# Two expert sums in memory instead of one, layer 1 in one matmul, and a loop of steps written out

### Which function is being tuned?

```python
logits = jnp.einsum('bsd,de->bse', x, gate_weight)            # x: normalised tokens, 2304 an image
affinity = jax.nn.softmax(logits, axis=-1).transpose(0, 2, 1)
gating, index = jax.lax.top_k(affinity, k)                    # each of 16 experts picks k = 288 tokens
x_in = jnp.take_along_axis(x[:, None, :, :], index[..., None], axis=2)
h = jax.nn.gelu(jnp.einsum('bekd,edh->bekh', x_in, w1) + b1[None, :, None, :])
x_e = jnp.einsum('bekh,ehd->bekd', h, w2) + b2[None, :, None, :]
weighted = gating[..., None] * x_e
out = out.at[jnp.arange(Bx)[:, None], idx_flat].add(vals_flat)  # a token can be picked by several experts
t = t + out                                                   # t: the tokens ahead of their norm
```

### Which lines change?

Scatters of even experts (and of even groups of mixed rows) add into one tensor in memory, those of odd ones into a second, each with its own count of what has landed. The second tensor's part for an image is set to zero by a copy from memory to memory at the start of the image's step; the first gets the residual as before. The last stage fetches both, and DVE adds them (`join`) ahead of the turn (`flip`). Turned rows go straight into `PH`, where layer 1's result is written afterwards, so layer 1 is one matmul of 288 columns instead of one of 256 and one of 32. The loop over steps 4 to 13 is written out, and counts are plain numbers. `xm` and `ahead` on DVE state waits more.

```diff
 def landed(img, e):
-    return img * ADDS + (e + 1) * 32 + e // 4 * 16
+    return added(img, e) + 32
...
     m.clear(s)
...
+    join(0)
     flip(0)
...
-    with eng.engine.Fori(2, 7) as i:
-        step(eng, i * 2, 0)
-        step(eng, i * 2 + 1, 1)
-    step(eng, 14, 0)
+    for s in range(3, 15):
+        step(eng, s, s % 2)
...
+            def clear(self, s):
+                sp.wait_ge(S["spare"], 48)
+                sp.sem_inc(S["sp_turn"], 1)
+                sp.dma_start(acc_of[1][s], zero_dram.rearrange("(i p) c -> p i c", p=128)).then_inc(S["cleared"], 16)
...
-                sp.dma_start(FT[n % 2][:], acc_of[s - 3, :, 3 * n:3 * n + 3, :]).then_inc(fetched[n % 2], 16)
+                for part, acc in ((FT, acc_of[0]), (FB, acc_of[1])):
+                    sp.dma_start(part[n % 2][:], acc[s - 3, :, 3 * n:3 * n + 3, :]).then_inc(fetched[n % 2], 16)
...
                 e = (j - 4) % E
-                wait(pool, S["acc_stored"], (img + 1) * 16)
+                to = e % 2
+                wait(pool, S["cleared"] if to else S["acc_stored"], (img + 1) * 16)
                 pool.wait_ge(S["bank6_clear"], k)
-                wait(pool, S["acc_added"], added(img, e))
+                wait(pool, acc_added[to], added(img, e))
...
-                nc.scalar.activation(XG[j % 2][:], bank6[:, 0:2 * FULL], ACT.Copy).then_inc(S["bank6_clear"], 1)
+                nc.scalar.activation(PH[:, j % NH, 0:2 * FULL], bank6[:, 0:2 * FULL], ACT.Copy).then_inc(S["bank6_clear"], 1)
...
             def xm(self, s, par, t):
+                dve.wait_ge(S["out_pe"], done(s, t))
+                wait(dve, S["se_done"], s + 1)
...
             def ahead(self, s, n):
+                wait(dve, S["searched"], self.step_of(s, 3 * n + 1))
...
-                wait(dve, S["acc_added"], landed(img, e - NY))
+                wait(dve, acc_added[e % 2], landed(img, e - NY))
...
+            def join(self, s, n):
+
+                wait(dve, fetched[n % 2], (s - 3) * 96 + (n // 2 + 1) * 32)
+                v.tensor_tensor(FT[n % 2][:], FT[n % 2][:], FB[n % 2][:], ALU.add).then_inc(S["joined"], 1)
...
-                mm(bank7[:, 0:2 * FULL], w1s[:, j, :], XG[j % 2][:], start=True, stop=True)
-                mm(bank7[:, 2 * FULL:CAP], w1s[:, j, :], XM[j // 4 % 2][:, j % 4 * SHORT:(j % 4 + 1) * SHORT],
-                   start=True, stop=True).then_inc(S["bank7_pe"], 1)
+                mm(bank7[:, 0:CAP], w1s[:, j, :], PH[:, j % NH, :], start=True, stop=True).then_inc(S["bank7_pe"], 1)
```

More of the change, by code:

```diff
@@ L45, with added_mixed @@
 MIXED, LISTS = 2 * E, 2 * E + QUADS
-ADDS = 16 * (2 * E + QUADS)
+HALF_ADDS = 16 * (E + QUADS // 2)
 SPARE = B * L
 def added(img, e):
-    return img * ADDS + e * 32 + e // 4 * 16
+    if e < 0:
+        img, e = img - 1, e + E
+    quads_before = (e // 4 + 1 - e % 2) // 2
+    return img * HALF_ADDS + e // 2 * 32 + quads_before * 16
 def landed(img, e):
-    return img * ADDS + (e + 1) * 32 + e // 4 * 16
+    return added(img, e) + 32
+def added_mixed(img, n):
+    if n < 0:
+        img, n = img - 1, n + QUADS
+    return img * HALF_ADDS + (n + 1) * 64 + n // 2 * 16
 DIAG = QD * EG * RD * 2 + RD
@@ L118, in build_program @@
     rows_dram = [nc.dram_tensor(f"rows_dram{i}", (L, RW), F32).ap() for i in range(2)]
-    acc_dram = nc.dram_tensor("acc_dram", (SPARE + 128, C), F32).ap()
+    acc_dram = [nc.dram_tensor(f"acc_dram{i}", (SPARE + 128, C), F32).ap() for i in range(2)]
+    zero_dram = nc.dram_tensor("zero_dram", (L, C), F32).ap()
     slots_dram = nc.dram_tensor("slots_dram", (B, EG * DIAG), F32).ap()
@@ L122, in build_program @@
         psum = keep.enter_context(nc.psum_tensor("psum", [128, 8, 512], F32))
-        whole(nc, keep, psum, x, mats, vecs, fc1, gate, winx, convw, w1, b1, w2, b2, rows_dram, acc_dram, slots_dram, out)
+        whole(nc, keep, psum, x, mats, vecs, fc1, gate, winx, convw, w1, b1, w2, b2, rows_dram, acc_dram, zero_dram, slots_dram, out)
 class Program:
[L128 to L137, removed]
+    n6 = n7 = 0
     def bank6(self):
         self.n6 += 1
-        return self.at6 + self.n6
+        return self.n6
     def bank7(self):
         self.n7 += 1
-        return self.at7 + self.n7
+        return self.n7
     def nothing(self, *args):
@@ L160 @@
     gather = turn_mixed = turned_mixed = turn = turned = layer1 = before = gelu = layer2 = weigh = scatter = nothing
-    fetch = flip = flipped = put = nothing
+    fetch = join = flip = flipped = put = clear = nothing
 IDLE = Program()
@@ L190, in step @@
 def step(eng, s, par, mix=True, last=False, search=True, stream=True, older=True, first=False, fin=True):
-    eng.begin(s)
     m = eng if mix else IDLE
@@ L235, in layer1 @@
             k_first[j] = eng.bank7()
-            eng.layer1(s, j, k_first[j], k_turn[j])
+            eng.layer1(s, j, k_first[j], max(k_turn[j], k_mixed[j // 4]))
     def before(j):
@@ L287, in fetch, with join @@
             eng.fetch(s, n, k_flip[n - 2])
+    def join(n):
+        if fin:
+            eng.join(s, n)
     def flip(n):
@@ L304, in step @@
         gather(1)
+    m.clear(s)
     q.lg_scale(s)
@@ L536, in step @@
     decide(13)
+    join(1)
     flip(1)
@@ L611, in step @@
     f.cen1(nxt, other, 2)
+    join(3)
     flip(3)
@@ L620, in step @@
     before(10)
+    join(2)
     flip(2)
@@ L707, in step @@
     m.x2(s, par, 0)
+    join(4)
     flip(4)
@@ L740, in step @@
     put(4)
+    join(5)
     flip(5)
@@ L760, in image_steps @@
 def image_steps(eng):
-    begin_with = eng.begin
-    begin_with(0)
     first_norm(eng, 0, 0)
@@ L767, in image_steps @@
     step(eng, 2, 0, older=False, first=True, fin=False)
-    step(eng, 3, 1)
-    with eng.engine.Fori(2, 7) as i:
-        step(eng, i * 2, 0)
-        step(eng, i * 2 + 1, 1)
-    step(eng, 14, 0)
+    for s in range(3, 15):
+        step(eng, s, s % 2)
     step(eng, 15, 1, last=True)
@@ L776, in image_steps, with whole @@
     step(eng, 18, 0, mix=False, search=False, stream=False)
-def whole(nc, ctx, psum, x, mats, vecs, fc1, gate, winx, convw, w1, b1, w2, b2, rows_dram, acc_dram, slots_dram, out):
+def whole(nc, ctx, psum, x, mats, vecs, fc1, gate, winx, convw, w1, b1, w2, b2, rows_dram, acc_dram, zero_dram, slots_dram, out):
     def sb(name, shape, dt=F32):
@@ L868, in whole @@
     YM = [sb(f"YM{i}", [128, C]) for i in range(2)]
-    XG = [sb(f"XG{i}", [128, 2 * FULL]) for i in range(2)]
-    XM = [sb(f"XM{i}", [128, 4 * SHORT]) for i in range(2)]
     PH = sb("PH", [128, NH, CAP])
@@ L873, in whole @@
     FT = [sb(f"FT{i}", [128, 3, C]) for i in range(2)]
+    FB = [sb(f"FB{i}", [128, 3, C]) for i in range(2)]
     OT = [sb(f"OT{i}", [128, 3 * 128]) for i in range(2)]
@@ L882, in whole @@
              "bank6_pe bank6_clear bank7_pe bank7_clear "
-             "matched at_match scaled spare pool_turn sp_turn acc_stored rows_stored slots_stored slots_loaded acc_added").split()
+             "matched at_match scaled spare pool_turn sp_turn acc_stored cleared joined rows_stored slots_stored slots_loaded").split()
     S = {n: ctx.enter_context(nc.semaphore("m_" + n)) for n in names}
-    x_loaded, gathered, mixed, fetched, put_done, stacked = (
+    x_loaded, gathered, mixed, fetched, put_done, acc_added, stacked = (
         [ctx.enter_context(nc.semaphore(f"m_{n}{i}")) for i in range(c)]
-        for n, c in (("x_loaded", 2), ("gathered", NG), ("mixed", 2), ("fetched", 2), ("put", 2), ("stacked", TH)))
+        for n, c in (("x_loaded", 2), ("gathered", NG), ("mixed", 2), ("fetched", 2), ("put", 2), ("acc_added", 2),
+                     ("stacked", TH)))
     block = ctx.enter_context(nc.Block())
@@ L893, in whole @@
     rows_of = [rows.rearrange("(i p) c -> p i c", p=128) for rows in rows_dram]
-    acc_of = acc_dram[0:SPARE].rearrange("(b i p) c -> b p i c", b=B, p=128)
+    acc_of = [acc[0:SPARE].rearrange("(b i p) c -> b p i c", b=B, p=128) for acc in acc_dram]
     def interior(par, t):
@@ L911, in _ @@
             sp.dma_start(b2s[row:row + E, :], b2).then_inc(S["consts"], 16)
-        sp.dma_start(acc_dram[SPARE:SPARE + 128], LR[:]).then_inc(S["spare"], 16)
+        for i in range(2):
+            sp.dma_start(acc_dram[i][SPARE:SPARE + 128], LR[:]).then_inc(S["spare"], 16)
+        sp.dma_start(zero_dram.rearrange("(i p) c -> p i c", p=128), LR[:].unsqueeze(1).to_broadcast([128, NT, C])).then_inc(S["spare"], 16)
         sp.dma_start(w1s[:], w1).then_inc(S["weights"], 16)
@@ L936, in store_acc @@
                 sp.sem_inc(S["sp_turn"], 1)
-                sp.dma_start(acc_of[s], XT[:, :, 0:C]).then_inc(S["acc_stored"], 16)
+                sp.dma_start(acc_of[0][s], XT[:, :, 0:C]).then_inc(S["acc_stored"], 16)
             def store_rows(self, s, par):
@@ L952, in store_slots @@
                 wait(sp, S["slots_stored"], s * 16)
-                sp.wait_ge(S["spare"], 16)
+                sp.wait_ge(S["spare"], 48)
                 sp.sem_inc(S["sp_turn"], 1)
@@ L969, in fetch @@
                 if n < 2:
```

(33 more changed lines are left out.)

### Where does the old version spend its time?

How to read it: one execution, slowest core, us unless ns; L and a number is a source line. 1 busy time by engine, 2 the same in 40 slices (tenths; PEclk the granted TensorE clock), 3 DMA queues, 4 the chain that set the end, 5 groups by cost and what they waited for, 6 DMA issues and landing times.

```text
span 2513.6 us, 41808 instructions
## 1 busy us (share of the span) xinstructions
PE 1940.5 (77%) x12104; PEld 1163.7 (46%) x12104; DVE 1762.1 (70%) x4446; ACT 1610.5 (64%) x3141; POOL 1576.9 (63%) x1169
## 2 busy tenths in 40 slices
PE   2787888888887889888888888787888888746551
PEld 1333455554544545455445554444555555534331
DVE  2469796878787787869687878778696868653000
ACT  2455586767767677768676776767686867545220
POOL 0000276858677776768686867777686858676763
PEclk8988999999999999999999999999999999855555
DMA  3130435363546455454646454645546363434332
GB/s 101 48 97 22 116 59 111 79 151 78 122 87 135 87 131 103 109 123 83 150 80 151 82 119 83 141 86 121 111 102 131 79 150 61 85 63 88 54 64 52
DMA packets 275584, 244.85 MB, mean 97 GB/s; under 512 B 46240, under 2 KB 245264, under 8 KB 273040
## 3 DMA queue, kind: packets, MB, share of 16 engines
q0 software_dynamic: 101376, 80.29, 23.3%
q1 hardware_dynamic: 173968, 161.69, 22.4%
HBM read 83.71 MB, written 99.16 MB: 73 GB/s over the span
## 4 chain that ended last, share of the span: by engine, by line
PE 25%; issue 21%; POOL 15%; DMA 14%; DVE 13%; ACT 10%; SPq 2%; POOLq 0%; DVEq 0%; ACTq 0%
POOL acc_dram L1035 8%; DMA acc_dram<-Y,IDA 8%; PE psum L1561 8%; POOL G L1016 5%; DMA GM<-rows_dram,IDX 3%; DVE hots L1437 3%; PE psum L1586 2%; PE psum L1779 2%; DVE DH L1324 2%; PE psum L1671 2%; PE psum L1595 1%; ACT hots L1168 1%; SPq L931 1%; DMA G<-rows_dram,IDX 1%; PE psum L1790 1%
## 5 line engine op out<-in xcount | busy, mean ns | idle before, releaser
L1035 POOL DMA_INDIRECT acc_dram<-Y,IDA x512 | 848.1, 1656 | 375.2 <-DMA acc_dram<-Y,IDA 159.3
L1016 POOL DMA_INDIRECT G<-rows_dram,IDX x512 | 559.4, 1092 | 448.0 <-issue 430.1
L1437 DVE TENSOR_SCALAR_CACHE_REDUCE hots<-A,cand 96x384 f32<-96x384 f32 x720 | 400.8, 604 | 23.0 <-ACT A L1157 16.8
L1548 DVE TENSOR_TENSOR Y<-psum,GT 128x256 f32<-128x256 f32 x256 | 108.0, 422 | 215.1 <-PE psum L1790 156.4
L1561 PE MATMUL psum<-SQ,m_all 128*128 128x384 f32 x576 | 224.5, 514 | 38.1 <-ACT SQ L1074 26.7
L1561 PE MATMUL psum<-U,m_all 128*128 128x384 f32 x576 | 220.6, 513 | 11.5 <-DVE U L1364 5.8
L1202 ACT ACTIVATE PH<-psum,b1s 128x288 f32<-128x288 f32 x256 | 126.4, 494 | 147.7 <-PE psum L1780 143.9
L1779 PE MATMUL psum<-XG,w1s 128*128 128x256 f32 x512 | 188.9, 455 | 26.3 <-ACT PH L1202 10.8
L1177 ACT ACTIVATE XG<-psum 128x256 f32<-128x256 f32 x256 | 97.2, 380 | 152.7 <-PE psum L1773 151.7
L1586 PE MATMUL psum<-stack,wconv 96*32 96x384 f32 x1536 | 159.4, 546 | 30.1 <-DMA stack<-XS 18.6
L1790 PE MATMUL psum<-w2s,PH 128*128 128x128 f32 x1024 | 176.0, 300 | 0.0
(11 more groups left out here) (205 smaller groups left out, 4620.9 us busy)
## 6 DMA issues: line engine op xcount, KB each, us to landing
stack<-XS SPq DMA_DIRECT2D x384, 100.0 KB
rows_dram<-XT SPq DMA_DIRECT2D x16, 1296.0 KB, 7.3
X<-in_x SPq DMA_DIRECT2D x16, 1152.0 KB, 6.2
acc_dram<-XT SPq DMA_DIRECT2D x16, 1152.0 KB
FT<-acc_dram SPq DMA_DIRECT2D x96, 192.0 KB, 3.0
out<-OT SPq DMA_DIRECT2D x96, 192.0 KB
DH<-XS SPq DMA_DIRECT2D x96, 100.0 KB
DU<-XS SPq DMA_DIRECT2D x96, 100.0 KB
```

Of the source, the lines that this page charges most:

```text
L1016: nc.gpsimd.indirect_dma_start(G[e % NG][:, c, :], None, rows_dram[of], bass.IndirectOffsetOnAxis(IDX[of][:, col:col + 1], 0)).then_inc(ga ...
L1035: nc.gpsimd.indirect_dma_start(acc_dram, bass.IndirectOffsetOnAxis(IDA[of][:, col:col + 1], 0), Y[e % NY][:, c, :], None, compute_op=ALU.a ...
L1437: last = v.tensor_scalar((GT1, EQ1, P1)[i], A[:], cand[:, i + 1:i + 2].bitcast(F32), 0.0, ALU.is_ge, ALU.add, accum_out=cnt[:, i:i + 1])
```

### What were the times without the change?

| | before |
|---|---|
| time, median of 3 runs (lowest to highest) | 2516.68 us (2512.17 to 2518.06) |
| span of the profiled execution | 2513.6 us (no other time is given for it) |
| PE busy / DVE busy / ACT busy / POOL busy | 77% / 70% / 64% / 63% |
| POOL scatter, L1035 (x512) / gather, L1016 (x512), mean of one | 1656 ns / 1092 ns |
| POOL's gap between two issues that wait for nothing | 0.30 us |
| DVE multiply into Y, 128x256, L1548, mean of one | 422 ns |
| DMA `rows_dram<-XT`, 1296 KB, issue to landing | 7.3 us |
| DMA engines' mean busy share in steps 3 to 9 | about 0.5 |

### What happened to the run time?

Faster: a run takes 2.6% less time than it did.

The changed kernel takes 2446.66 us (median of 4 runs, 2438.46 to 2462.87) where the one before took 2515.22 us beside it. The ratio is 0.9735, 95% interval 0.9705 to 0.9765. The prediction was 2360 us with a range from 2290 to 2425: the direction was right, but less than half of the gain came. The profiled execution took 2438.46 us, with a span of 2436.7 us.

A forecast was written before the change was run, and what follows sets the result against it. The prediction took POOL and PE to share the bound. From 2517 us it took 130 for 13 steps at 10 us each and 30 at the end, and added 3 on the final path: 2360 us, range 2290 to 2425.

The forecast's parts named there:

- the loop's edge: At the turn of the step loop: 3 us or a little more every second step, giving 2 us a step.
- The scatters' waits, 240 us, nearly go: On POOL: with two sums, waits for earlier adds to land, 15 to 20 us a step, nearly vanish.
- POOL holds PE up by 4 to 7 us a step: On PE: waits for mixed rows, 98.8 us in 24 waits; 4 to 7 us a step expected back.
- Layer 1's second matmul: On PE in layer 1: sparing this matmul, 0.30 us an expert, gives about 4 us a step.
- At the end 30 us: In the last 66 us, some 25 us of POOL time go, with a few more in steps 16 and 17.
- Six joins a step are 3 us of a DVE that has room: On DVE: six added joins, each near 422 ns, cost 3 us a step of an engine with room.
- The way to be slower that I named: Joins stall DVE behind late fetches while clearing copies delay gathers: 5 us a step beyond POOL's gains, 2570 us; slower 0.04.

### Why was the prediction wrong in size?

The main cause of the measured gain is that scatters of odd and even experts no longer wait for each other: with that wait alone put back, and all else of the change kept, the kernel took 2586.4 us, 140 us more than the changed one. The main cause of the missing part is where the joins stand in the order of VectorE (DVE), for which TensorE (PE) waits: with three of the six moved earlier, and nothing else changed, it took 2356.7 us, 90 us less.

That this is 3 us from the forecast of 2360 is in part luck. The 13 steps then lost 136 us against the kernel before, 62 of PE's idle time and 74 of its busy time. The sum had terms for the first, the waits for gathered rows and the loop's edges. For the second it had only the spared matmuls, some 17 us by the start times below; the rest went with a granted clock of 0.99 for 0.95, and the sum had no term for the clock.

- "The scatters' waits, 240 us, nearly go": right. They fell to 37 us. POOL now waits 5.6 us a step for the next image's lists instead.
- "POOL holds PE up by 4 to 7 us a step, and that much comes back": right for these waits. In steps 3 to 15 PE's waits for gathered and mixed rows fell from 32.3 + 67.1 us to 8.1, by 7.0 us a step. The step itself fell by only 3.4 us, as the joins' waits took their place.
- "Layer 1's second matmul gives 4 us a step and the loop's edge 2": mis-sized. From the first matmul's start to that of the next instruction it was 0.65 us with two matmuls and is 0.57 with one, which is 0.08 us an expert and 1.3 a step, as the 0.30 us of the second overlapped its neighbours:

```profile
1367.73 0.68 PE L1779 MATMUL psum<-XG,w1s 128*128 128x256 f32 x2
1368.24 0.30 PE L1780 MATMUL psum<-XM,w1s 128*128 128x32 f32 x2
1368.38 0.31 PE L1693 MATMUL psum<-m_all,X 128*128 128x128 f32 x1
...
1481.81 0.73 PE L1811 MATMUL psum<-PH,w1s 128*128 128x288 f32 x2
1482.38 0.27 PE L1725 MATMUL psum<-m_all,X 128*128 128x128 f32 x1
```

The loop had four edges between its turns, with 11.5 us of idle time in all, and not one in every second of 13 steps. With all but the two sums changed, the time was 0.999 of before [0.9962, 1.0018]: neither gained anything as long as there was one sum. What they give beside two sums was not tried by itself.
- "At the end 30 us": right, 315.7 to 283.6 us is 32 us. With the scatters in one order again the end took 320.0 us, so there the whole gain is theirs.
- "Six joins a step are 3 us of a DVE that has room", put at nothing in the steps: this is the step that failed. The price is right (0.54 us each) and DVE did have room (busy 1452 of 1742 us). But a join stands between the fetch of two sums and their turn, which PE does at a fixed place in its order, and in DVE's fixed order the joins stand behind work that itself waits for PE and ACT. PE waited 65.0 us for them in the 13 steps, and its clock fell too: the same 9380 matmuls kept PE busy 1494 us at a granted clock of 0.94, and 1424 us at 0.99 once three joins stood earlier and the waits were down to 5.9 us. I charged an operation by its engine's free time and not by its place in two orders.

The way to be slower that I named, joins that stall, was thus the right suspect, with two details wrong: in the 13 steps no join waited for its fetch, it was PE that waited for the joins, and this cost 7 us a step out of the gain without exceeding it. (Late fetches held joins up only in the last steps, six times, 39.4 us in all; with the join left out these steps took 2.4 us less.) That forecast had paired it with clearing copies that delay gathers. The copies and doubled fetches raised the moved data from 244.85 to 283.38 MB, but the kernel with three joins earlier has them all and reached the forecast, so they did not hold it; what they cost by themselves was not tried. With the scatters in one order again the changed kernel took 2586.4 us, and the kernel with the rest of the change but one sum 2517.6; so two tensors, copies, doubled fetches and joins cost 69 us there. PE waits 63.6 us for the joins in that kernel's 13 steps, which makes them the likely part, but how the 69 us divide is open.

The Trainium skill's page "Perfetto Trace Analysis", section "Tensor Engine Instruction (MATMUL, LD_WEIGHTS)", says that VectorE, ScalarE and GpSimd work strictly first in, first out, while TensorE can only pull weight loads ahead. The trace agrees as far as it goes: the last join, whose data had landed some 39 us earlier, started right behind the statistics.

### What carries over to other kernels?

An operation put on an engine with room is free only if its place in that engine's order comes before the moment when another engine needs it. Find the consumer's place, and put the operation as early as its data allow. When a serial resource is relieved, list what its consumers will wait for next: here the new operation itself was that. And read the busy time of PE beside its instruction count and clock: the same matmuls took 70 us more or less, which the list of waits doesn't show.

### What did the hardware show that I had not expected?

Small idle times can cost PE more than their length. With the last join late, PE idled 2.24 us at each step's edge. At the end of step 8 the granted clock was 1.00 up to that wait and 0.50 behind it, and the 48 matmuls of the next convolution took 5.1 to 7.4 us at the 12 edges where this wait stands ahead of them. In every kernel in which this wait was gone they took 4.08 us at each edge. The kernel before shows the same: at the loop's four edges PE idled 2.6 to 3.1 us and the 48 took 5.8 to 7.4 us, at all others 4.08. So a turn of that loop cost more than the idle time that the prediction saw.

But idle time by itself does not tell which stretch will be slow. With the last join moved alone, PE's idle time over 13 steps was the same within 1.2 us and its busy time 34 us less, though a wait of 1.84 us had come up behind the convolution. With three joins moved, a stretch of 12.6 us with PE busy for only 7.9 kept 1.00. With the join left out, PE idled 222 us in 13 steps and was busy 1451 at 0.97; with three joins moved it idled 226 and was busy 1424 at 0.99. And moving the second join, in mid-step, won as much as moving the one at the edge. What decides it is open.

The Trainium skill's page "TensorE: Matmul & The Clock Gate", section "What's actually happening", says that the clock knows two levels and that activity releases it from the lower. The stretches at 0.50 and 1.00 agree with that.
